# A listed order for the first step, and weight and sequence preparation moved between engines

**Profiler page.** The page is one execution under the profiler, slowest core; times in us unless marked ns, Lnnn a source line. Parts: engine busy times, 40 slices in busy tenths (PEclk is TensorE's granted clock), DMA queues, the critical chain, the costliest instruction groups (busy, mean ns, idle before and its releaser), DMA issues.

```text
span 1133.6 us, 19565 instructions
## 1 busy us (share of the span) xinstructions
PE 949.7 (84%) x7826; PEld 747.4 (66%) x7826; DVE 739.2 (65%) x1240; ACT 668.7 (59%) x1088; POOL 305.2 (27%) x205
## 2 busy tenths in 40 slices
PE   1758378987868989887989899999999989977874
PEld 1556256766755767666666777787787767766654
DVE  6878685646444466767687556656556665777777
ACT  5646436656356656775676566657657565655632
POOL 2744440332120122343342101112111014133220
PEclk7889679998988999999999999999999999999988
DMA  7040133557437872545553635365463973543412
GB/s 265 1 166 32 47 122 87 141 123 149 132 104 177 204 188 76 141 112 121 159 122 76 149 107 115 88 169 104 94 162 89 219 174 64 112 103 75 112 56 75
DMA packets 289563, 136.23 MB, mean 120 GB/s; under 512 B 268865, under 2 KB 271297, under 8 KB 288961
## 3 DMA queue, kind: packets, MB, share of 16 engines
q1 hardware_dynamic: 289472, 134.98, 47.2%
HBM read 46.70 MB, written 16.95 MB: 56 GB/s over the span
## 4 chain that ended last, share of the span: by engine, by line
PE 35%; DVE 26%; issue 14%; ACT 14%; POOL 5%; DMA 4%; SPq 1%; ACTq 0%; POOLq 0%; DVEq 0%
PE cP L1110 8%; PE cM L1110 8%; PE cQ L1110 7%; DVE smx L1562 5%; POOL wsum L596 4%; ACT arena L987 4%; DVE W L1335 4%; DVE arena L1539 3%; PE psV L1153 2%; PE psS L1176 2%; PE psT L1176 2%; PE psV L1157 1%; ACT arena L818 1%; DVE arena L1414 1%; DMA staging<-w_qkv 1%
## 5 line engine op out<-in xcount | busy, mean ns | idle before, releaser
L1110 PE MATMUL cP<-U,W 128*128 128x256 f16 x1728 | 214.1, 284 | 34.8 <-DVE W L1335 18.3
L1110 PE MATMUL cM<-U,W 128*128 128x256 f16 x1728 | 209.9, 280 | 35.5 <-DVE W L1335 13.0
L1110 PEld LDWEIGHTS cP<-U,W 128*128 128x128 f16 x1728 | 173.8, 101 | 73.9 <-ACT y_all L871 17.6
L1110 PE MATMUL cQ<-U,W 128*128 128x256 f16 x1728 | 205.8, 276 | 18.1 <-DVE W L1335 14.1
L1110 PEld LDWEIGHTS cM<-U,W 128*128 128x128 f16 x1728 | 171.5, 100 | 73.1 <-issue 13.9
L1110 PEld LDWEIGHTS cQ<-U,W 128*128 128x128 f16 x1728 | 168.9, 98 | 52.4 <-DVE W L1335 9.2
L1539 DVE SCALAR_TENSOR_TENSOR arena<-arena,smx 128x1024 f16<-128x1024 f32 x128 | 175.1, 1368 | 9.0 <-ACT arena L1000 8.3
L1000 ACT ACTIVATE arena<-arena,smx 128x1024 f16<-128x1024 f32 x128 | 147.0, 1148 | 4.2
L632 POOL TENSOR_TENSOR ap<-ap 128x512 f32<-128x512 f32 x24 | 35.8, 1490 | 371.3 <-ACT ap L883 371.3
L980 ACT ACTIVATE smx<-smx,tiny 128x1 f32<-128x1 f32 x128 | 37.1, 290 | 155.9 <-DVE smx L1562 155.6
L1562 DVE TENSOR_REDUCE smx<-psS 128x1 f32<-128x1024 f32 x64 | 77.8, 1215 | 41.0 <-PE psS L1176 40.5
(11 more groups left out here) (201 smaller groups left out, 1258.1 us busy)
## 6 DMA issues: line engine op xcount, KB each, us to landing
staging<-w_qkv SPq DMA_DIRECT2D x28, 512.0 KB, 5.6
U<-kept_u SPq DMA_DIRECT2D x21, 520.0 KB, 4.9
U<-kept_u SPq DMA_DIRECT2D x7, 780.0 KB, 4.9
kept_u<-temp_b SPq DMA_DIRECT2D x9, 520.0 KB, 3.3
arena<-x_tok SPq DMA_DIRECT2D x8, 512.0 KB, 6.8
arena<-arena SPq DMA_DIRECT2D x16, 256.0 KB, 3.7
W<-x_tok SPq DMA_DIRECT2D x4, 1024.0 KB, 5.8
out_tok<-W SPq DMA_DIRECT2D x3, 1024.0 KB, 4.9
```

The costliest lines, as they stand in the source:

```text
L1110: last = mm(out, W[:, j, wl, c, QTAPS * (3 * family + third) + tap, :], u[:, ul, c, at + tap:at + tap + QUART], start=((g, c, t) in OPENER ...
```

**Old kernel.**

| What | Value |
|---|---|
| Median of 3 runs (lowest to highest) | 1137.94 us (1136.56 to 1140.9) |
| The profiled execution's own time, its span | 1135.47 us, 1133.6 us |
| Mean granted TensorE clock, as a share of full speed | 0.938 |
| Busy share of PE, DVE, ACT, POOL | 84%, 65%, 59%, 27% |
| Start of the value transposes that close step 0 (PE psT L1208) | 177.83 us |
| PE busy in 30 us each: 0 to 180 us | 4.55, 22.91, 19.33, 21.13, 11.70, 21.68 us |
| DVE busy in 30 us each: 0 to 180 us | 18.91, 26.98, 21.75, 23.29, 20.25, 19.99 us |
| PE busy in 30 us from 300, 510 and 750 us | 19.16, 24.28, 30.00 us |
| GpSimd, one 128x512 weight sum in step 0, by source | 1365 to 1675 ns |
| VectorE, two fine differences of 128x518 (L1368) in step 0 | 12 take 16.8 us |
| VectorE, differences of 128x1038 (L1348) in step 0 | 4 take 4.8 us |
| ACT waits for DMA of weights to be squared (L798), 300 to 420 us | 12.2 us |

**Reference program.**

```python
# x: (4, 256, 32, 32) f32, seen as 4 batches of 256 channels x 1024 tokens
x = x + conv_block(_ln_c(x))          # _ln_c: layer norm over the channels of a token
#   conv_block(xf):
qkv = conv1d_same(group_norm(xf), qkv_w, qkv_b)   # 256 -> 768 channels, 16 taps
w = softmax(einsum('bct,bcs->bts', q * s, k * s)) # 4 heads of 64 channels, 1024 x 1024
h = einsum('bts,bcs->bct', w, v)
h = conv1d_same(h, proj_w, proj_b)                # 5 taps
return xf + h
t = tokens of x;  t = t + ffn(_ln_t(t))           # ffn: digit shift written back as one-hot adds
```

**Change tried.** In step 0 the weight sums go through four buffers for each tile in turn, two of them borrowed from storage that is free at that time; GpSimd, not VectorE, forms the differences of batch 1; a root is asked for at one place of VectorE's order and used at a later one; each engine has a new listed order. In steps 1 to 4 the high parts of batches 2 and 3 are made by GpSimd, not ScalarE; the squares of tiles 3 to 5 come in 24 pieces of 256 KB through `wsum`; copies of attention results go ahead of the exponential; and the order of weight parts and slots changes.

```diff
-        BY_HALF = (0, 1, 4, 6, 8, 10, 12, 2, 3, 5, 7, 9, 11, 13)
+        BY_HALF = (0, 1, 4, 6, 10, 8, 2, 12, 3, 5, 11, 7, 9, 13)
+        def sum_home(m, at):
+            if m >= 3 or at % 4 < 2:
+                return wsum[:, at % 2]
+            if m == 2:
+                return wst_b[:, 0, 0, at % 2 * QTAPS:(at % 2 + 1) * QTAPS]
+            return y_all[:, T + at % 2 * HALF:T + (at % 2 + 1) * HALF].rearrange("p (k o) -> p k o", o=P)
+        def u_high(eng, b, part):
...
+            if b < 2:
+                nc.scalar.activation(u_part(u, part, 0), u_source(b, part), ACT.Copy).then_inc(S["uhi_done"], 1)
+            else:
+                nc.gpsimd.tensor_copy(u_part(u, part, 0), u_source(b, part)).then_inc(S["uhi_done"], 1)
+            def load_chunk(q):
+                if q >= 2:
+                    sp.wait_ge(S["chunk_done"], q - 1)
+                else:
+                    sp.wait_ge(S["wlo_done"], PARTS * 3)
...
+            def first_sum(m, h):
+                order = sums_of(m)
+                at = order.index(h)
+                if at >= 4:
+                    pool.wait_ge(S["wlo_done"], place(m, order[at - 4]))
...
+            def square_chunk(q):
+                act.wait_ge(S[f"chunk_in{q % 2}"], 16 * (q // 2 + 1))
+                a(wsum[:, q % 2], wsum[:, q % 2], ACT.Square, accum_out=chunk_sum[:, q // 8, q % 8:q % 8 + 1]) \
+                    .then_inc(S["chunk_done"], 1)
...
-                rstd(ch, dve, ln[:, b, :, 1], 1e-6, ln[:, b, :, 1], "ln_var", "ln_sq", q + 1)
+                rstd_ask(ln[:, b, :, 1], 1e-6, 0, "ln_var")
+
+            def layer_norm_end(q):
+                ch, b = norm_chains[q], BATCH_AT[q]
+                rstd_end(ch, dve, ln[:, b, :, 1], 0, "ln_sq", q + 1)
...
# GpSimd, step 0
-                commons(0, 1)
-                u_low(1, 0)
-                sums(2, 1)
-                u_low(1, 1)
+                join_common(0, 1)
+                fine_differences(pool, g, 1, 0)
+                add_common(0, 1, 0)
+                add_common(0, 1, 1)
+                u_low(1, 0)
+                differences(pool, g, 1, 0)
+                u_low(1, 1)
+                differences(pool, g, 1, 1)
+                fine_differences(pool, g, 1, 1)
...
# VectorE, step 0
+                w_lo(0, 6)
+                layer_norm_end(1)
+                w_lo(0, 7)
+                w_add(1)
+                w_lo(0, 8)
...
# ScalarE, steps 1 to 7
+                    if k >= 1 and i == 1:
+                        heads_out(k - 1, 3)
+                    if attn and i in (7, 11, 15):
+                        heads_out(k, i // 4 - 1)
...
+                    if conv and i in (1, 7, 13):
+                        main_copy(n, p, i // 6)
+                    for entry in ACT_BEHIND.get(n, {}).get(i, []):
+                        extra(*entry)
```

More of the change, by code:

```diff
@@ L241, in pow2, with rstd_ask, rstd_end @@
             ch.step(v.tensor_scalar(inverse.bitcast(I32), bits[:, 0:1], 1.0, -k * EXP23, ALU.mult, ALU.add))
-        def rstd(ch, eng, var, eps, out, sq_asked, sq_done, runs):
+        def rstd_ask(var, eps, at, asked):
+            nc.vector.tensor_scalar(nt[:, 0, at:at + var.shape[-1]], var, eps, None, ALU.add).then_inc(S[asked], 1)
+        def rstd_end(ch, eng, out, at, sq_done, runs):
             v = nc.vector
[L246 to L249, removed]
+            n, s, q = (nt[:, r, at:at + out.shape[-1]] for r in range(3))
             eng.wait_ge(S[sq_done], runs)
@@ L367, in wait @@
                 eng.wait_ge(S[name], value)
+        def u_high(eng, b, part):
+            u = u_home(b, part)
+            wide = part in (0, 4, 5)
+            if wide:
+                eng.wait_ge(S["sub_done"], 2 * (FAMILIES * b + max(part - 3, 0) + 1))
+            elif part > 1:
+                eng.wait_ge(S["diff_done"], 2 * b + part - 1)
+            else:
+                eng.wait_ge(S["eo_done"], (2, 4 + 2, 4 * NB, 4 * NB)[b])
+                if b >= 2:
+                    eng.wait_ge(S["edges"], 2)
+                if b == 3:
+                    eng.wait_ge(S["eo_in"], 16)
+            if b >= 2 or (b == 1 and part > 1):
+                wait(eng, "ub_out" if wide else "ua_out",
+                     16 * (FAMILIES * (b - 1) + (max(part - 3, 0) if wide else part - 1)))
+            if b < 2:
+                nc.scalar.activation(u_part(u, part, 0), u_source(b, part), ACT.Copy).then_inc(S["uhi_done"], 1)
+            else:
+                nc.gpsimd.tensor_copy(u_part(u, part, 0), u_source(b, part)).then_inc(S["uhi_done"], 1)
@@ new lines, in differences @@
+        def differences(eng, ops, b, d):
+            e, df, _ = sequences(b)
+            if b < 2:
+                eng.wait_ge(S["eo_done"], 4 * (b + 1))
+            elif b == 2:
+                eng.wait_ge(S["eo_done"], 4 * NB)
+                eng.wait_ge(S["edges"], 2)
+            else:
+                eng.wait_ge(S["eo_in"], 16)
+            wait(eng, "ulo_done", SPLITS * (b - 1) + 3 + d if b != 3 else SPLITS * 3)
+            ops.tensor_tensor(df[:, d, :, 0:SEQW - 1], e[:, :, 1, d:d + SEQW - 1], e[:, :, 0, 1:SEQW],
+                            ALU.subtract).then_inc(S["diff_done"], 1)
@@ new lines, in fine_differences @@
+        def fine_differences(eng, ops, b, f):
+            src, into = source(b, f), sequences(b)[2][f]
+            if f == 0:
+                if b < 2:
+                    eng.wait_ge(S["eo_done"], 4 * b + 2)
+                    eng.wait_ge(S["pads"], 5)
+                    wait(eng, "ulo_done", SPLITS * b)
+                else:
+                    eng.wait_ge(S["diff_done"], 2 * b + 2)
+            else:
+                eng.wait_ge(S["diff_done"], 2 * b + f)
+                if b < 2:
+                    wait(eng, "ulo_done", (0, SPLITS * (b - 1) + 5, SPLITS * b + 1)[f])
+                else:
+                    eng.wait_ge(S["sub_done"], 2 * (FAMILIES * b + 1))
+                    eng.wait_ge(S["ulo_done"], SPLITS * b + (0, 2, 1)[f])
+            for q in range(2):
+                ops.tensor_tensor(into[:, :, q, 0:QW - 1], src[:, :, 2 * q:2 * q + SEQW - 3:2], src[:, :, 1:SEQW - 1:2],
+                                ALU.subtract).then_inc(S["sub_done"], 1)
@@ L484, in _ @@
             sp.dma_start(kept_u[0], U[:, :]).then_inc(S["u0_out"], 16)
-            load_x(3)
-            for part in range(4):
-                store_u(1, part)
+            load_w(2, range(4), [("wlo_done", PARTS)])
+            store_u(1, 0)
+            store_u(1, 1)
             keep_eo()
-            for part in (4, 5):
-                store_u(1, part)
+            store_u(1, 2)
             copy_k(0, 0)
+            store_u(1, 3)
+            store_u(1, 4)
+            store_u(1, 5)
             for q in range(4):
@@ L503, in _ @@
                         store_u(2, BATCH_2[u])
-                    if k == 0 and u == 10:
-                        store_u(2, 5)
+                    if k == 0 and u == 14:
                         load_eo()
-                    if k == 0 and u in BATCH_3:
+                    if k in (0, 1) and 3 <= u < 15:
+                        load_chunk(12 * k + u - 3)
+                    if k == 1 and u in BATCH_3:
                         store_u(3, BATCH_3[u])
[L509 to L525, removed]
+                    if k == 1 and u == 12:
+                        load_w(3, range(4), [("ulo_done", SPLITS * NB)])
+                    if k == 2 and u in (7, 11):
+                        load_w(4, (0, 1) if u == 7 else (2, 3), [("wlo_done", PARTS * 3 + (8 if u == 7 else PARTS))])
+                    if k == 3 and u == 3:
                         load_w(5, (2, 3), [("wlo_done", PARTS * 5)])
@@ new lines, in first_sum @@
+            def first_sum(m, h):
[3 more added lines that the diff above has]
+                    pool.wait_ge(S["wlo_done"], place(m, order[at - 4]))
+                elif m == 1 or (m == 2 and at < 2):
+                    pool.wait_ge(S["wlo_done"], place(m - 1, sums_of(m - 1)[(8, 9, 6, 7)[at]]))
+                elif m == 2:
+                    pool.wait_ge(S["wlo_done"], place(1, 10))
+                if at in (2, 4, 5, 7, 8) or (m and at == 0):
+                    pool.wait_ge(S["wsum_done"], SUMS * m + at)
+                weights_in(pool, m, part_of(h)[0])
+                if h in (4, 5):
+                    pair = [sum_home(m, order.index(2 * (h - 4) + t)) for t in range(2)]
+                else:
+                    pair = raw_pair(m, h)
+                g.tensor_tensor(sum_home(m, at), pair[0], pair[1], ALU.add).then_inc(S["wsum_done"], 1)
@@ L573, in sums @@
             def sums(m, i):
-                order, stage = sums_of(m), wst(m)
+                order = sums_of(m)
                 for at in (2 * i, 2 * i + 1):
                     h = order[at]
[L578 to L581, removed]
+                    pool.wait_ge(S["wlo_done"], place(m, order[at - 2]) if at >= 2 else
+                                 place(m - 1, sums_of(m - 1)[SUMS - 2 + at]))
```

(306 more changed lines are left out.)

307 lines of the change are left out of this document (122 added, 185 removed), and 33 rows, old and new, of tables (ACT_BEFORE, ACT_BEHIND, DVE_AT, POOL_AT).

**Predicted.** Step 0 was taken as bound by weight preparation, engines waiting in a circle of two buffers, and steps 2 to 4 as losing about 69 us to preparation. 1137.9 - 20 (step 0) - 15 (of the 69) = 1103 us; range 1076 to 1137.

**After the run.** Run time went down by 6.3%.

The changed kernel takes 1066.98 us (1065.32 to 1068.66) where the one before takes 1138.2 us beside it: ratio 0.9372, 95% interval 0.9348 to 0.9397, so 71 us less. The profiled execution has a span of 1066.0 us; the two profiled executions are 67.6 us apart.

A forecast was written before the change was run, and what follows sets the result against it.

The forecast's parts named there:

- a change of order that the forecast named in one short sentence: ScalarE's copies: going ahead of the exponential, they free a bank earlier; no size of their own within the 15 us.
- Step 0: minus 20 us: Step 0: four buffers and parted roots open the circle of waiting engines; end near 158 us, where it was 178.
- Parted roots: Step 0: with four buffers they open the circle in which ScalarE stands 30.0 us before roots not yet asked for.
- VectorE's 131 us of busy time in step 0 become 120: Step 0: batch 1's differences leave VectorE, about 11 us of 131 busy, and cost GpSimd an estimated 15 us.
- Steps 1 to 4 gain 15 us: Steps 2 to 4 lose about 69 us to preparation beside the attention; 15 us of that is taken as gain.
- the two reasons with numbers: ScalarE gives up twelve high parts (about 10 us) and no longer waits 12.2 us for whole weight tiles to square.
- Steps 5 to 7 don't change: Steps 5 to 7: no change in time, so nothing in the sum.
- the last step has no term: Last step: the sum has only minus 20 and minus 15 us, with nothing for this step.
- The new slots of the weight preparation in steps 3 and 4: Steps 3 and 4: the prediction gives no size for new slots, saying only that these steps still carry the same splits.
- Slower because GpSimd's order holds too much: Differences and high parts precede sums on GpSimd; steps 0, 1, 2 each 5 us later, 1153 us; chance of slower 0.13.

**Why the prediction was wrong in size, though not in direction.**

The main cause of the measured 71 us is a change of order that the forecast named in one short sentence and gave no price of its own: ScalarE's copies out of TensorE's banks, above all of the attention product, now stand ahead of the exponential of the same unit. Put alone into the kernel before, it makes that kernel 40.6 us faster (1138.97 to 1098.41 us); taken out of the changed kernel, it costs 37.4 us, a little over half of the 71. The attention half alone costs 31.7 us.

*Step 0: minus 20 us, to end near 158 us, because four buffers in place of two open a circle of waits.* Right in place and, as to the buffers, in mechanism. It ended at 154.7 us, 23.1 us earlier. With two buffers in place of four in the changed kernel, and six entries moved so that it can run, it ended at 171.1 us and the kernel took 1087.24 us, 20.3 us more. TensorE's waits for low weight parts fell from 45.4 to 15.4 us. That the size came out is in part luck: the forecast added up 120 us of busy VectorE and about 35 us of delays, which is 155 and not 158, and the step has 134.2 us and 20.5 us.

*Parted roots (asked for at one place, used at a later one) open the circle as well.* Wrong. With every root asked and taken in one place step 0 ended at 152.4 us and the kernel took 1064.59 us, no slower. The forecast read 30.0 us of ScalarE standing in front of roots. But that wait did not hold up the step. VectorE, which is busy for most of it, waited for roots only this long in the kernel before (waits of VectorE, 0 to 180 us):

```profile
DVE nt L251 <- ACT nt L720: 3.2, 8, 0.8
```

*VectorE's 131 us of busy time in step 0 become 120, as the differences leave it.* Wrong: it was busy 134.2 us in the shorter step 0. The differences did leave it, at 11.6 us for GpSimd (6.2 + 5.4) where 15 was estimated, but the instructions that stayed took longer. The groups of low parts in step 0, before, then after:

```profile
L1335 DVE SCALAR_TENSOR_TENSOR W<-wsum,tiny,W 128x512 f16<-128x512 f32 x30 | 25.6, 884 | 16.0 <-ACT W L781 16.0
```

```profile
L1513 DVE SCALAR_TENSOR_TENSOR W<-wsum,tiny,W 128x512 f16<-128x512 f32 x18 | 19.1, 1069 | 0.0
...
L1513 DVE SCALAR_TENSOR_TENSOR W<-y_all,tiny,W 128x512 f16<-128x512 f32 x8 | 9.6, 1204 | 0.0
```

All low parts together take 52.4 us where they took 46.0, and the 142 instructions on 8 columns or fewer about 45 us where they took 33. With two buffers in the changed kernel, where GpSimd waits more, VectorE was busy only 116.8 us. The idle time of 16.0 us in front of the low parts is gone, though, and that made up for it: VectorE is now busy for 86% of step 0.

*Steps 1 to 4 gain 15 us, of about 69 us that steps 2 to 4 lose to preparation beside the attention.* This is the step that failed. Steps 2 to 4 gained 40.6 us (35.8 with step 1, which became longer), and the reasons given for the 15 were not those that paid. (The loss itself is 362.6 less three times 98.05, which is 68.4 us.) The forecast counted ScalarE's high parts and its waits for transfers as saved. In the kernel before, in steps 1 and 2, it waited for stores and for the weight tiles to be squared (waits of ScalarE, 180 to 420 us):

```profile
ACT temp_a L767 <- DMA kept_u<-temp_a: 20.1, 4, 7.5
ACT temp_b L767 <- DMA kept_u<-temp_b: 17.4, 2, 10.6
ACT wsum L798 <- DMA staging<-w_qkv: 12.2, 2, 7.1
```

The squares now come in 24 pieces, each loaded shortly before ScalarE squares it, and the wait came back under another name (waits of ScalarE, 155.8 to 388.3 us of the kernel after):

```profile
ACT wsum L894 <- DMA wsum<-w_qkv: 51.8, 19, 8.5
```

That is 51.8 us against 49.7. With all the copies put back late and the rest of the change kept, steps 1 and 2 took 242.7 us together against 239.9 in the kernel before, and steps 1 to 4 together gained 6.6 us. So the two reasons with numbers, 10 us of high parts and 12.2 us of waits, show no gain in steps 1 and 2, and the copies, which gave most of it, had no price of their own. Step 1 even became 4.9 us longer, although the copies alone shorten it by 6.2 us in the kernel before. In the chain of waits of step 1 the transfers of the pieces have 17.7%, about 21 of 116.4 us; GpSimd's high and low part of the sequence, behind a store, stand in it too (kernel after, 155.8 to 272.2 us; start us, us, what):

```profile
198.72 3.47 DMA kept_u<-temp_b
...
203.44 3.02 POOL temp_b L645
206.51 4.41 DMA wsum<-w_qkv
```

In step 2 one late piece even holds back a copy that was moved ahead of the exponential, with VectorE and TensorE behind it (timeline of the kernel after):

```profile
376.16 0.63 ACT L894 ACTIVATE wsum<-wsum 128x512 f32<-128x512 f32 x1 [8.51 <-DMA wsum<-w_qkv]
...
376.90 0.59 ACT L949 ACTIVATE arena<-psV 64x512 f32<-64x512 f32 x1
...
377.52 0.69 DVE L1692 SCALAR_TENSOR_TENSOR arena<-psV,arena 64x512 f32<-64x512 f32 x1 [8.56 <-ACT arena L949]
...
378.37 1.86 PE L1347 MATMUL psV<-arena 128*128 128x256 f16 x8 [9.69 <-DVE arena L1692]
```

What the pieces and the high parts on GpSimd cost, each by itself, was not tried.

What paid was the order of copies. VectorE takes its instructions in order, and its addition of the attention product to the heads' sum waited for ScalarE's copy in all 32 cases (waits of VectorE over the whole kernel, before, then after):

```profile
DVE arena L1546 <- ACT arena L853: 70.8, 32, 5.1
```

```profile
DVE arena L1692 <- ACT arena L949: 17.2, 5, 8.6
```

The first line is 2.2 us each time, in the middle of a unit, in which VectorE does neither the next maximum nor a low part, and TensorE may not open the bank, the storage of that product. The Trainium skill, page "PSUM — Partial Sum Buffer", section "Engine vs sequencer instructions", says that the queues of ScalarE, VectorE and GpSimd are strictly first in, first out; the trace agrees, as VectorE stands idle 2.07 us in front of that addition, for a copy of 0.59 us, and starts nothing else in that time.

*Steps 5 to 7 don't change, and the last step has no term.* Step 5 took 98.05 us before and 98.9 after, since TensorE is hardly ever idle there: the same 2.2 us wait costs nothing where there is slack. The last step, where the chain of the attention and of the projection is tight again, fell from 180.7 to 172.1 us, and the forecast had zero for it. With the copies early alone it is 172.3 us, so this is the same cause.

*The new slots of the weight preparation in steps 3 and 4* got no price; with the old order and slots put back the changed kernel took 1072.27 us, 5.3 us more. *Slower because GpSimd's order holds too much* didn't come for the whole. GpSimd waited for stores in steps 1 and 2 (19.1 us for the wide buffer, 12.1 us for the narrow one), and no wait of TensorE there is put down to it. But step 1 did become longer, and the chain above has GpSimd's work in it, so a part of this may be true.

By undoing one part at a time the copies (37.4), the buffers (20.3) and the slots (5.3) come to 63 of the 71 us. The parts need not add up, since the copies alone gave 40.6 us in the kernel before. About 8 us are not put down to a part; what is left for them is the listed order, the differences and high parts given to GpSimd, and the pieces.

**What to carry to other kernels.**

A short copy that frees a bank or feeds another engine belongs ahead of the long instruction of the same unit: look for a pair of engines that waits the same time in every repetition (here 32 times, 70.8 us), and ask what stands in front of the short instruction. Price each wait by whether the engine that waits is the one whose time counts; 30 us of ScalarE's waiting in front of roots was worth nothing, 2.2 us a time on VectorE in front of a copy was worth about half of the gain. A change of order in a loop acts in every step where the loop is tight, the last one too, and a wait for transfers that is cut into small pieces is not gone until the sum of the pieces has been read.

**What the runs showed of the hardware.**

VectorE and GpSimd slow each other. The same low part of 128x512 takes 740 to 2649 ns on VectorE in step 0 of the kernel after. Its mean is 884 ns in the kernel before, where GpSimd is busy for 44% of step 0, 898 ns with two buffers (50%), 1069 and 1204 ns with four (58%), and 1178 and 1317 ns with four buffers and the roots in one place (61%). GpSimd's sum of 128x512 takes 1262 to 2252 ns in the kernel after. Instructions on 8 columns or fewer suffer as well. The same eight of them (the fourth step of every root, L262) in step 0, first of the kernel after, then of that with two buffers:

```profile
L262 DVE TENSOR_SCALAR nt<-nt 128x8 f32<-128x8 f32 (+1 forms) x8 | 5.9, 740 | 0.3
```

```profile
L262 DVE TENSOR_SCALAR nt<-nt 128x8 f32<-128x8 f32 (+1 forms) x8 | 1.4, 172 | 0.3
```

One of the eight in the timeline of the kernel after, beside a subtraction of GpSimd:

```profile
100.62 2.02 POOL L413 TENSOR_TENSOR arena<-arena 128x1038 f32<-128x1038 f32 x1
...
100.72 1.95 DVE L262 TENSOR_SCALAR nt<-nt 128x8 f32<-128x8 f32 x1
102.70 0.17 DVE L263 TENSOR_TENSOR ln<-nt 128x8 f32<-128x8 f32 x1
```

The Trainium skill, page "SBUF — State Buffer", section "SBUF: two separate sides", says that the two share a pair of ports under an exclusive lock, taken on VectorE's side by an instruction in a 2-port mode or with two SBUF inputs and held for a whole instruction, while the other engine fully blocks. The trace agrees: the instruction on 8 columns, 0.17 us elsewhere, lasts 1.95 us and ends 0.03 us behind GpSimd's, however small it is itself. So a GpSimd that pauses less makes VectorE's instructions longer. With the differences given to GpSimd and two buffers VectorE was busy 116.8 us in step 0; with four buffers the same instructions took 134.2 us.
